# Five small operations per group of a top-64 attention on another engine, and a mask loaded in another place

## What was changed

Three operations on 128 x 4 values behind the first round's MAX8 (`some`, `rowmax`, `leftmax`) and two around the reciprocal of the row sums (the subtraction and the product with the head mask) are issued by GpSimd instead of VectorE. The first round's MAX8 get a buffer of their own, double buffered. The reciprocal stays on VectorE and is made one step earlier. GpSimd runs two more steps. The mask's own block goes; its transfer is issued between `ctxT` and `ahead` in the program's first block, and GpSimd waits for it at its first use.

```diff
--- before.py
+++ after.py
@@ -606,6 +606,7 @@
         if a.topk and 0 <= g < n:
 
             act.wait_ge(k.sem("topk_step"), 64 * (g + 1))
+            act.wait_ge(k.sem("leftmax_ready"), g + 1)
             for i in range(4):
                 last = nc.scalar.activation(a.left[:, g % 2, i, :], a.left[:, g % 2, i, :], ACT.Exp, bias=a.leftmax[:, g, i:i + 1], scale=a.scale,
                                             accum_out=a.leftsum[:, g, i:i + 1])
@@ -645,15 +646,18 @@
                 nc.vector.tensor_scalar(a.rowmax[:, g, 0:w], a.rowmax[:, g, 0:w], -a.scale, None,
                                         ALU.mult).then_inc(k.sem("rowmax_ready"), 1)
         run(a.slot(s, 3))
+        g = s - a.out_lag + 1
+        if a.topk and 0 <= g < n:
+            dve.wait_ge(k.sem("rowsum_ready"), g + 1)
+            nc.vector.reciprocal(a.rowsum[:, g, :], a.rowsum[:, g, :]).then_inc(k.sem("inverse_ready"), 1)
         g = s - a.out_lag
         if 0 <= g < n:
             w = len(a.groups[g][4])
-            dve.wait_ge(k.sem("picked_ready" if a.topk else "exp_ready"), g + 1)
-            if a.topk:
-                link(nc.vector.tensor_tensor(a.rowsum[:, g, 0:w], a.rowsum[:, g, 0:w], a.leftsum[:, g, 0:w], ALU.subtract))
-            link(nc.vector.reciprocal(a.rowsum[:, g, 0:w], a.rowsum[:, g, 0:w]))
-            link(nc.vector.tensor_tensor(a.factor[:, g, 0:w, :], a.rowsum[:, g, 0:w].unsqueeze(2).broadcast_to([P, w, 2]),
-                                         k.hmask64[:, :].unsqueeze(1).broadcast_to([P, w, 2]), ALU.mult))
+            dve.wait_ge(k.sem("factor_ready" if a.topk else "exp_ready"), g + 1)
+            if not a.topk:
+                link(nc.vector.reciprocal(a.rowsum[:, g, 0:w], a.rowsum[:, g, 0:w]))
+                link(nc.vector.tensor_tensor(a.factor[:, g, 0:w, :], a.rowsum[:, g, 0:w].unsqueeze(2).broadcast_to([P, w, 2]),
+                                             k.hmask64[:, :].unsqueeze(1).broadcast_to([P, w, 2]), ALU.mult))
             dve.wait_ge(k.sem("out_ready"), g + 1)
             if g >= 2:
                 dve.wait_ge(k.sem("folded_ready"), g - 1)
@@ -811,16 +815,6 @@
 def pairs64(qchunks, shared):
     n = min(4, qchunks)
     return [[(c, 0 if shared else c, 0 if shared else c, 0) for c in range(g, g + n)] for g in range(0, qchunks, n)]
-
-
-def load_mask(k, mask8, name):
-    with k.nc.Block() as block:
-
-        @block.sync
-        def _(sp):
-            sp.dma_start(mask8[:, :], k.dram[name]).then_inc(k.sem("mask_loaded"), 16)
-            sp.wait_ge(k.sem("mask_loaded"), 16)
-    k.clear()
 
 
 class Ahead:
@@ -943,16 +937,16 @@
         qT = k.xn[:, :, :].rearrange("p t d -> p (t d)").rearrange("p (c n) -> p c n", c=CHUNKS)
         if topk:
             low = k.sb(ctx, "key_low", [P, PER_TILE, CTX])
-            mask8 = k.sb(ctx, "key_mask", [P, BATCH * CTX], U8)
+            mask8 = k.key_mask
             work = k.sb(ctx, "topk_work", [P, 2, 4, CTX])
             best = k.sb(ctx, "topk_best", [P, 4, 8])
+            first = k.sb(ctx, "topk_first", [P, 2, 4, 8])
             some = k.sb(ctx, "some_unmasked", [P, 4])
             a.left = work
             a.leftmax = k.sb(ctx, "left_max", [P, len(a.groups), 4])
             a.leftsum = k.sb(ctx, "left_sum", [P, len(a.groups), 4])
             a.masked = k.sb(ctx, "masked_scores", [P, 2, 4, CTX])
             a.ahead = Ahead(k)
-            load_mask(k, mask8, "mask_xattn")
         project(k, [(w["wq"], c * P, qT[:, c, :], w["bq"][:, c:c + 1], ACT.Identity) for c in range(CHUNKS)])
         with nc.Fori(0, TILES // unroll) as t:
 
@@ -975,22 +969,16 @@
                     dve.wait_ge(k.sem("topk_step"), best_keys.done - back)
 
                 for r in range(8):
-                    src = work[:, g % 2] if r else sc
+                    src, eight = (work[:, g % 2], best) if r else (sc, first[:, g % 2])
+                    if r == 0 and g >= 2:
+                        dve.wait_ge(k.sem("rowmax_ready"), g - 1)
                     for i in range(4):
                         if g or r:
                             settled(3)
-                        step(nc.vector.max(best[:, i, :], src[:, i, :]))
-                    if r == 0:
-                        settled(0)
-                        nc.vector.tensor_scalar(some[:, :], best[:, :, 0], NEG, None, ALU.is_gt)
-                        nc.vector.tensor_scalar(a.rowmax[:, g, :], best[:, :, 0], -a.scale, None, ALU.mult).then_inc(k.sem("rowmax_ready"), 1)
+                        step(nc.vector.max(eight[:, i, :], src[:, i, :]))
                     for i in range(4):
                         settled(3)
-                        step(nc.vector.match_replace(work[:, g % 2, i, :], best[:, i, :], src[:, i, :], NEG))
-                    if r == 0:
-
-                        dve.wait_ge(k.sem("rowmax_ready"), g + 1)
-                        nc.vector.tensor_tensor(a.leftmax[:, g, :], a.rowmax[:, g, :], some[:, :], ALU.mult)
+                        step(nc.vector.match_replace(work[:, g % 2, i, :], eight[:, i, :], src[:, i, :], NEG))
 
             with nc.Block() as block:
 
@@ -1008,12 +996,14 @@
                         return
                     nc.gpsimd.memset(a.ahead.padded, 0.0).then_inc(k.sem("padding_ready"), 1)
                     tile(0)
-                    for s in range(len(a.groups) + 1):
+                    for s in range(len(a.groups) + 3):
                         if s < len(a.groups):
                             j, b = a.groups[s][0:2]
                             if s % CHUNKS == 0:
 
                                 seq = s // CHUNKS
+                                if s == 0:
+                                    pool.wait_ge(k.mask_loaded, 16)
                                 nc.gpsimd.tensor_copy(low[:, b, :], mask8[:, bass.ds((t * unroll * PER_TILE + seq) * CTX, CTX)]
                                                       ).then_inc(k.sem("low_step"), 1)
                                 pool.wait_ge(k.sem("low_step"), 2 * seq + 1)
@@ -1028,12 +1018,30 @@
                             if s % a.per_tile == 1 and j + 1 < unroll:
                                 rows(j + 1)
                                 tile(j + 1)
-                        if s >= 1:
+                        if s < len(a.groups):
+
+                            pool.wait_ge(k.sem("topk_step"), 64 * s + 4)
+                            top = first[:, s % 2, :, 0]
+                            if s:
+                                pool.wait_ge(k.sem("leftmax_ready"), s)
+                            nc.gpsimd.tensor_scalar(some[:, :], top, NEG, None, ALU.is_gt).then_inc(k.sem("some_ready"), 1)
+                            nc.gpsimd.tensor_scalar(a.rowmax[:, s, :], top, -a.scale, None, ALU.mult).then_inc(k.sem("rowmax_ready"), 1)
+                            pool.wait_ge(k.sem("some_ready"), s + 1)
+                            pool.wait_ge(k.sem("rowmax_ready"), s + 1)
+                            nc.gpsimd.tensor_tensor(a.leftmax[:, s, :], a.rowmax[:, s, :], some[:, :], ALU.mult).then_inc(k.sem("leftmax_ready"), 1)
+                        if 1 <= s <= len(a.groups):
 
                             g = s - 1
                             pool.wait_ge(k.sem("left_ready"), g + 1)
                             nc.gpsimd.tensor_tensor(a.probs[:, g % 2], a.probs[:, g % 2], work[:, g % 2],
                                                     ALU.subtract).then_inc(k.sem("picked_ready"), 1)
+                            nc.gpsimd.tensor_tensor(a.rowsum[:, g, :], a.rowsum[:, g, :], a.leftsum[:, g, :], ALU.subtract).then_inc(k.sem("rowsum_ready"), 1)
+                        if s >= 3:
+
+                            g = s - 3
+                            pool.wait_ge(k.sem("inverse_ready"), g + 1)
+                            nc.gpsimd.tensor_tensor(a.factor[:, g, :, :], k.hmask64[:, :].unsqueeze(1).broadcast_to([P, 4, 2]),
+                                                    a.rowsum[:, g, :].unsqueeze(2).broadcast_to([P, 4, 2]), ALU.mult).then_inc(k.sem("factor_ready"), 1)
 
                 @block.sync
                 def _(sp):
@@ -3659,6 +3667,9 @@
         k.ahead_loaded = ctx.enter_context(nc.semaphore("ahead_loaded"))
         k.keys_loaded = {layer: [ctx.enter_context(nc.semaphore(f"keys{layer}_loaded{i}")) for i in range(2)] for layer in (3, 6)}
         k.values_loaded = {layer: [ctx.enter_context(nc.semaphore(f"values{layer}_loaded{i}")) for i in range(2)] for layer in (3, 6)}
+        k.mask_loaded = ctx.enter_context(nc.semaphore("key_mask_loaded"))
+        entry = ExitStack()
+        k.key_mask = k.sb(entry, "key_mask", [P, BATCH * CTX], U8)
         k.kv3 = nc.dram_tensor("kv3", (BATCH, P, 4096), F32).ap()
         k.kv6 = nc.dram_tensor("kv6", (BATCH, P, 1536), F32).ap()
         with nc.Block() as block:
@@ -3672,6 +3683,7 @@
                 n = dram[f"w{layers[0]}"].shape[1]
                 sp.dma_start(k.weights[layers[0] % 2][:, 0:n], dram[f"w{layers[0]}"]).then_inc(loaded, 16)
```

(3 more changed lines are left out.)

## What the kernel has to compute

```python
def _L0_xattn_ref(q, k, v, mask, topk, wq_w, wq_b, wk_w, wk_b, wv_w, wv_b, wo_w, wo_b):
    ...
    scores = jnp.einsum('bhqd,bhkd->bhqk', qh, kh) / np.sqrt(DHEAD)
    neg = jnp.finfo(scores.dtype).min
    scores = jnp.where(mask[:, None, None, :], scores, neg)
    if topk and 0 < topk < scores.shape[-1]:
        vals, idx = jax.lax.top_k(scores, topk)
        ...
        scores = jnp.full_like(scores, neg).at[bI, hI, qI, idx].set(vals)
    probs = jax.nn.softmax(scores, axis=-1)
    ctx = jnp.einsum('bhqk,bhkd->bhqd', probs, vh)
    ctx = ctx.transpose(0, 2, 1, 3).reshape(q.shape[0], q.shape[1], HID)
    return ctx @ wo_w.T + wo_b
...
x = x + _L0_xattn_ref(_layernorm(x, axis=-1), ctx_1024, ctx_1024, mask_BxS2_bf1, 64, ...)
```

## Baseline

| what | before |
| --- | --- |
| time, median of 3 | 2941.28 us (2940.17 to 2944.24) |
| the profiled execution's own time | 2932.6 us |
| its span in the trace | 2930.7 us |
| busy over the span: PE, DVE, ACT, GpSimd | 71%, 71%, 37%, 31% |
| DVE busy from 51.60 to 810.00 us (758.40 us) | 754.14 us |
| DVE, 31 L985, 31 L986, 31 L993 (mean of one) | 170, 162, 152 ns |
| DVE, 27 L653, 27 L654, 27 L655 (mean of one) | 177, 178, 167 ns |
| mean granted clock of PE, 51.6 to 810 us | 0.84 of full speed |

### Profiler output for the unedited kernel

One profiled execution on the slowest core, in us unless ns is written; L12 is line 12 of the kernel. 1 busy time (PEld: TensorE's weight loads), 2 busy tenths in 40 slices (PEclk: granted clock), 3 DMA queues, 4 the chain that ended last, 5 costly groups with the idle time before them and its releaser, 6 DMA issues. The chain is left out here.

```text
span 2930.7 us, 41836 instructions
## 1 busy us (share of the span) xinstructions
PE 2090.6 (71%) x14948; PEld 1418.4 (48%) x14948; DVE 2089.2 (71%) x5311; ACT 1097.8 (37%) x2265; POOL 900.1 (31%) x616
## 2 busy tenths in 40 slices
PE   6577777777668579975666568798886766466668
PEld 3355555555546367762124346447775454111135
DVE  3999999999945464555984766673553345798984
ACT  2334343433323224434332356442333334433322
POOL 2222222222204110002870022044330032398960
PEclk8788888888868689997898789998997789697989
DMA  4111111111110015420000023100000200000000
GB/s 176 54 58 62 58 62 58 62 58 62 58 38 3 31 42 201 174 106 34 0 0 1 9 93 100 48 0 1 1 1 1 74 30 30 0 1 0 0 0 15
DMA packets 41766, 131.95 MB, mean 45 GB/s; under 512 B 4448, under 2 KB 10720, under 8 KB 35680
## 3 DMA queue, kind: packets, MB, share of 16 engines
q1 hardware_dynamic: 41568, 129.36, 11.9%
HBM read 82.16 MB, written 47.19 MB: 44 GB/s over the span
## 5 line engine op out<-in xcount | busy, mean ns | idle before, releaser
L2910 POOL TENSOR_TENSOR sub_drive<-sub_delta_u,xn_tok 128x512 f32<-128x512 f32 x192 | 402.6, 2136 | 53.2 <-ACT xn_tok L2891 53.2
L989 DVE MATCH_REPLACE8 sub_topk_work<-sub_topk_best,sub_topk_work 128x256 f32<-128x256 f32 x896 | 356.3, 409 | 0.0
L2879 PE MATMUL banks<-sub_state_out,ident 128*128 128x512 f32 x384 | 254.1, 752 | 138.6 <-DVE sub_state_out L2930 137.6
L2920 DVE TENSOR_TENSOR_SCAN sub_state<-sub_decay,sub_drive 128x512 f32<-128x512 f32 x192 | 318.8, 1662 | 19.0 <-POOL sub_drive L2910 19.0
L982 DVE MAX8 sub_topk_best<-sub_topk_work 128x8 f32<-128x256 f32 x896 | 312.6, 411 | 0.0
L1035 POOL TENSOR_TENSOR sub_probs<-sub_probs,sub_topk_work 128x1024 f32<-128x1024 f32 x32 | 75.6, 2362 | 583.1 <-ACT sub_topk_work L610 583.1
L2879 PEld LDWEIGHTS banks<-sub_state_out,ident 128*128 128x128 f32 x384 | 69.6, 219 | 296.3 <-DVE sub_state_out L2930 293.8
L2897 ACT ACTIVATE sub_decay<-sub_delta,sub_neg_a 128x504 f32 x192 | 133.4, 713 | 161.0 <-DVE sub_state L2920 161.0
L487 PE MATMUL banks<-fold,sub_own_out 128*128 128x64 f32 x64 | 21.8, 443 | 208.6 <-DVE sub_own_out L660 208.6
L868 PE MATMUL banks<-ctx_feat,weights 128*128 128x256 f32 x512 | 149.6, 446 | 12.1 <-ACT weights L909 12.1
L875 PE MATMUL banks<-weights,ctx_feat 128*128 128x512 f32 x256 | 132.9, 646 | 10.9 <-ACT weights L909 10.9
(11 more groups left out here) (555 smaller groups left out, 5165.8 us busy)
## 6 DMA issues: line engine op xcount, KB each, us to landing
kv<-weights SPq DMA_DIRECT2D x144, 256.0 KB, 2.0
sub_kv_pairs<-kv SPq DMA_DIRECT2D x32, 1024.0 KB, 6.3
kv<-weights SPq DMA_DIRECT2D x16, 512.0 KB, 2.6
sub_kv_pairs<-kv SPq DMA_DIRECT2D x16, 512.0 KB, 3.6
ctx_feat<-in_ctxT SPq DMA_DIRECT2D x1, 4096.0 KB, 15.7
sub_kv_pairs<-kv SPq DMA_DIRECT2D x16, 256.0 KB, 3.9
sub_ctx_rows<-in_ctx SPq DMA_DIRECT2D x1, 4096.0 KB, 14.1
weights<-in_w SPq DMA_DIRECT2D x1, 3771.0 KB, 20.4
```

Of the source, the lines that this page charges most:

```text
L989: step(nc.vector.match_replace(work[:, g % 2, i, :], best[:, i, :], src[:, i, :], NEG))
L2879: nc.tensor.matmul(k.banks[:, c, :], k.ident[:, :], part[:, i % NP, :], start=(n == 0), stop=(n == STATES - 1)).then_inc(k.sem("parts_used ...
L2910: nc.gpsimd.tensor_tensor(drive[:, i % ND, :], du[:, c, cols], brow[:, n % (AHEAD + 1), :], ALU.mult).then_inc(k.sem("drive_ready"), 1)
L2920: nc.vector.tensor_tensor_scan(state[:, i % NS, :], decay[:, i % NB, :], drive[:, i % ND, :], 0.0, ALU.mult, ALU.add).then_inc(k.sem("scan ...
```

## On the chip

Run time went down by 1.3%.

The changed kernel takes 2904.87 us (median of 4, 2898.88 to 2908.52) against 2940.73 us (median of 4, 2939.49 to 2944.24): a ratio of 0.9874, 95% interval 0.9854 to 0.9894. That is 35.9 us less by the medians, faster beyond 0.2%.

The account below looks back on a forecast made before the run. The prediction took VectorE, busy nearly without a gap through the selections, as the limit. Savings of 14 + 11 + 9.5 less 1.5 us given back made 33 us, from 2941.3 to 2908 us, range 2902 to 2919 us.

Parts of the forecast that it names:

- The small operations: VectorE's selection groups: 14 us saved around the scaling in 28 groups, 11 us in the first rounds of 32.
- The per-group terms: VectorE, each group: 0.35 us saved in the first round, 0.50 us between row-sum subtraction and output scaling.
- The start: Program start: without the mask's block the query projection begins at about 20.6 us instead of 30.17, saving 9.5 us.
- GpSimd's room: GpSimd's masking of the next group: finished 3 us before VectorE needs it, some 1.7 us left after the change.
- The way to a slower kernel that was named: GpSimd's small operations take over 1 us each, VectorE waits 1.3 us more in 32 groups: 2950 us; slower given 0.01.
- The tail: Behind the last selection: the factor waits for GpSimd's last large subtraction, giving back 1.5 us.
- The sum: Whole kernel: 14 + 11 + 9.5 - 1.5 = 33 us less, from 2941.3 to 2908 us.

Follow-up runs that it names:

- the kernel with the memsets: The changed kernel with six linked 128 x 512 memsets on GpSimd ahead of each masking but the first; 2927.51 us against 2941.77 us, ratio 0.9954.

## Afterwards

### Why the prediction was right

The main cause, first: VectorE is the engine that never waits in the first sublayer's 32 groups, and the change took 0.90 us out of what it does in each full group (24.20 us before, 23.30 us after), without making it wait for anything new. From the first MAX8 to the first operation behind the last selection the time fell from 777.0 us (51.66 to 828.67) to 751.7 us (41.39 to 793.07): 25.3 us. The start gave 10.3 us more, and 1.3 us went behind the last selection: the first sublayer closed at 820.66 us instead of 854.97, 34.3 us earlier.

- **The small operations, forecast 25 us.** Measured 25.3 us over the selections. With the operations moved alone, and the mask left where it was, the selections took 26.1 us less, the first sublayer closed 25.3 us earlier (the start gave 0.5 us, 1.3 us went behind them), and the kernel took 2914.31 us against 2941.77. The per-group terms were 0.35 us in the first round (measured 2.87 us instead of 3.23) and 0.50 around the scaling (the three operations' 0.60 us became 0.09): 0.85 forecast, 0.90 measured. That the total came out so near is in part luck: at their measured size the terms add up to about 26.5 us, but about 0.8 us was lost in each of two groups where VectorE was held by GpSimd, as told below, and 0.7 us was won in one where it no longer was.
- **What these 0.90 us were.** More than half of it was waiting of linked operations for each other, not work. With all five operations left on VectorE, but set between rounds where none waited for another and all but one kept clear of GpSimd's large operations, a plain group took 23.67 us and the kernel 2919.2 us against 2939.11: 0.53 us came from the waits and their place alone, and the five operations cost only 0.37 us more than on GpSimd, 0.07 each. The prediction took the durations from starts of rows, waits included, and so it did not need to know the split.
- **The start, forecast 9.5 us.** With the mask's move alone the first MAX8 came 9.4 us earlier (51.66 to 42.22) and the sublayer closed 9.3 us earlier (854.97 to 845.67). In the changed kernel the first MAX8 came 10.3 us earlier, and the 0.8 us more are luck: TensorE's query projection took 8.90 us instead of 9.94, since its granted clock rose to the higher of its two levels 3.6 us into it and not 5.7. The context's transfer, still issued ahead of the mask, was not delayed enough to matter: the projection began at 20.94 us, where 20.6 was forecast.
- **GpSimd's room, forecast 3 us shrinking to 1.7.** Right in kind, and nearer than it said: the prediction read the room from one group. Over all groups but the first, the smallest was 2.04 us before and 0.95 us after. It held: VectorE waited for the masking only before its first group. With 3.44 us of empty work per group added to GpSimd, VectorE waited 12 times, together 18.9 us, and the first sublayer closed 19.3 us later, at 839.99 us. The way to a slower kernel that was named, GpSimd coming late with the masking, is thus a true one, but even with that empty work the kernel stayed at a ratio of 0.9954 to the one before. Its condition, operations of over 1 us each, was far off: the two that were put ahead of the masking take 0.20 us each. The 1.3 us of waiting per group that the prediction gave this way is not worked out from any row.
- **The tail, forecast 1.5 us back.** From the first operation behind the last selection to the close, 26.3 us before and 27.6 us after: 1.3 us back. VectorE waited 3.07 us at 801.68 us for a factor that GpSimd could make only behind its last large subtraction.
- **The sum, forecast 33 us, to 2908 us.** Measured 2904.87 us, inside the range of 2902 to 2919. The first sublayer lost 34.3 us in the trace; the timed medians lost 35.9 us. The remaining 1 to 2 us are within what the later sublayers vary: with identical instructions they took from 2075.73 to 2090.31 us in seven profiles, at granted clocks of TensorE of 0.86 and 0.87 of full speed.

What the prediction did not see is that VectorE and GpSimd can hold each other up. The trace of before showed it: once the subtraction of the row sums began while GpSimd was masking queries, and took 0.84 us instead of 0.15, until 170.28 us, with GpSimd's piece of work ending at 170.26. It is the reason why this line's mean is 177 ns where nearly every single one takes 0.15 us. Timelines of DVE, before and then after:

```profile
169.44 0.84 DVE L653 TENSOR_TENSOR sub_rowsum<-sub_rowsum,sub_left_sum 128x4 f32<-128x4 f32 x1
```

```profile
533.75 1.27 DVE L804 TENSOR_TENSOR x_tok<-sub_branch,x_tok 128x256 f32<-128x256 f32 x1
```

In the changed kernel this costs a little: where a tile's output is added to x, VectorE's two-input addition began while GpSimd was masking queries and took up to 1.27 us instead of 0.42 us (at 533.75 us, until 535.02, with GpSimd's work ending at 534.74); before, the longest of these took 0.74 us. The other way round, the four pieces of that masking took 4.22 us in all at 342.65 us, where such an addition ran beside them, and 4.04 us at 530.70 us. Groups with such an addition took 24.1 to 25.0 us, 0.8 to 1.7 us over the plain ones, where it had been 0.8 to 1.1 us. It would have cost far more with the operations kept on VectorE in a worse place: with the same five operations there, but those around the scaling one round later than in the run that took 2919.2 us, the product of the row inverses met GpSimd's large subtraction in 17 of 32 groups, groups took up to 25.86 us, and the kernel took 2943.74 us, a ratio of 1.0001, the whole gain of both parts gone.

### What to carry to other kernels

Where one engine is busy from end to end, read a small operation's price from the starts of its neighbours, not from its busy time: a chain of three dependent ones cost 0.60 us here, and each of them set apart 0.07 to 0.09 us, so that spreading them among independent work on the same engine may bring over half of what another engine brings. Before work is given to a helper, look for the smallest room over all periods, not for that of one (0.95 us against 4.45 us within the same kernel), since only the smallest tells when the helper becomes the limit. When VectorE operations with two inputs in SBUF are moved in time, look at what GpSimd does at the new place. A mean well above the single rows (177 ns against 0.15 us here) is a sign that some of them are being held.

### What the runs showed of the hardware

- A small tensor_tensor of VectorE from SBUF, 0.15 us by itself, took up to 2.34 us when it began during GpSimd's tensor_tensor of 128 x 1024, and ended within 0.03 us of it. In the same stretches MAX8 (0.41 us) and MATCH_REPLACE8 (0.41 us) kept their durations, and a reciprocal of 128 x 4 that began during GpSimd's masking (at 325.97 us, in the kernel with the memsets) took 0.17 us, as elsewhere.
- VectorE's scaling of the product in PSUM by the factor in SBUF was not held: 0.26 us at 345.99 us, during GpSimd's masking of queries (342.65 to 346.87 us), as where GpSimd was idle, and 0.26 us at 326.05 us during the masking of scores in the kernel with the memsets.
- The same operations on 128 x 4 and 128 x 8 values took GpSimd 0.20 to 0.23 us each and VectorE 0.15 to 0.18 us: at this size GpSimd takes some 0.05 to 0.07 us more. At 128 x 1024 GpSimd's took 2.35 us.
